# Routing weights of three batches spread over the partitions by DMA through DRAM instead of by matmul

## What was changed

For batches 0 to 2 the transposed weights (plain float32, no longer split in a high and a low part) are copied to RWS, written by four DMAs to a DRAM tensor, and read back by two DMAs that repeat each expert's row over 64 partitions, into buffers that are free by then: two slots of QX for batches 0 and 1, X for batch 2. VectorE multiplies with that copy instead of the bank that TensorE filled. Batch 3 keeps the matmul. In the table of steps the first pick, second pick, weights and transpose of batch 2 move from steps 44, 45, 46 and 48 to 42, 43, 44 and 45. The stores of batches 0 to 2 are issued in the steps of the queue rather than after them.

```diff
--- before.py
+++ after.py
@@ -101,8 +101,8 @@
     "inverse0": [9, 16, 25, 37], "normalise0": [10, 18, 27, 39], "inverse1": [12, 22, 31, None], "normalise1": [14, 24, 33, None],
     "last_normalise": [41, 42],
     "project": [15, 24, 34, 47], "residual": [15, 25, 35, 47], "ln2": [17, 27, 36, 48], "t2": [18, 28, 39, 49],
-    "x2h": [17, 27, 38, 49], "x2l": [18, 28, 39, 49], "logits": [19, 29, 41, 50], "sum": [19, 30, 41, 49], "first_pick": [20, 31, 44, 49], "pick": [22, 32, 45, 50],
-    "weights": [24, 34, 46, 52], "rt": [27, 35, 48, 54],
+    "x2h": [17, 27, 38, 49], "x2l": [18, 28, 39, 49], "logits": [19, 29, 41, 50], "sum": [19, 30, 41, 49], "first_pick": [20, 31, 42, 49], "pick": [22, 32, 43, 50],
+    "weights": [24, 34, 44, 52], "rt": [27, 35, 45, 54],
 
     "wo": [0], "bo": [1], "bias": [1],
 }
@@ -234,11 +234,13 @@
         DM = sb("DM", [P, B, NT]); EX = sb("EX", [P, B, NT]); SM = sb("SM", [P, B, NT])
         W1 = sb("W1", [P, B, NT]); W2 = sb("W2", [P, B, NT])
         RA = sb("RA", [P, B, NT, E]); RB = sb("RB", [P, B, NT, E]); RW = sb("RW", [P, B, NT, E])
-        RHL = sb("RHL", [P, B, NT, RR], F32R)
-        RWT = sb("RWT", [P, B, S], F32R)
+        RHL = sb("RHL", [P, B, NT, RR])
+        RWS = sb("RWS", [P, 2, P])
+        RWT = sb("RWT", [P, S], F32R)
 
         AR = sb("AR", [P, 2, S])
         SL, HID, OUT = XNT, PROB, XN
+        RWX = [QX[:, 1].bitcast(F32), QX[:, 2].bitcast(F32), X[:].rearrange("p b t d -> p b (t d)")]
 
         dring = [ps(f"dring{i}") for i in range(RING)]
         sring = [ps("sring0"), ps("sring1")]
@@ -254,6 +256,8 @@
         d_q = [sem(f"d_q{b}") for b in range(B)]
         d_m = [sem(f"d_m{b}") for b in range(B)]
         d_out = [sem(f"d_out{b}") for b in range(B)]
+        d_rws = [sem(f"d_rws{b}") for b in range(B - 1)]
+        d_rwx = [sem(f"d_rwx{b}") for b in range(B - 1)]
         pool_step = sem("pool_step")
         const_ready = sem("const_ready")
         xb_ready = sem("xb_ready"); rs1_ready = sem("rs1_ready"); rs2_ready = sem("rs2_ready")
@@ -334,6 +338,26 @@
                     sp.dma_start(QX[KR:KR + MR, b % QB, :, P * t:P * t + P].bitcast(F32),
                                  MT[MR * t:MR * t + MR, b % 2].bitcast(F32).unsqueeze(1).to_broadcast([MR, G, P])).then_inc(d_m[b], 16)
 
+            def send_weights(b):
+
+                sp.wait_ge(drained, DRAIN[("rt", b)] + 1)
+                for t in range(NT):
+                    sp.dma_start(spread[b, :, P * t:P * t + P], RWS[RR * t:RR * t + E, b % 2]).then_inc(d_rws[b], 16)
+                sp.wait_ge(d_rws[b], 16 * NT)
+                if b < B - 2:
+                    sp.wait_ge(s_done, CH * (b + 2))
+                else:
+                    sp.wait_ge(xn_ready, NT * B)
+                    sp.wait_ge(xb_ready, B)
+                for half in range(2):
+                    sp.dma_start(RWX[b][FE * half:FE * half + FE],
+                                 spread[b].rearrange("(o c j) s -> j o c s", j=2, o=1)[half].to_broadcast([FE, EC, S])).then_inc(d_rwx[b], 16)
+
+            def send_out(b):
+
+                sp.wait_ge(out_ready, b + 1)
+                sp.dma_start(tok(out, b), OUT[:, b % 2]).then_inc(d_out[b], 16)
+
             sp.dma_start(WGU[:, 0, 0:EC * P].rearrange("d (e f) -> d e f", e=E), w_g.rearrange("e d f -> d e f")).then_inc(d_ffn, 16)
             sp.dma_start(WGU[:, 1, 0:EC * P].rearrange("d (e f) -> d e f", e=E), w_u.rearrange("e d f -> d e f")).then_inc(d_ffn, 16)
             sp.dma_start(WGU[:, 0, EC * P:], s_g).then_inc(d_ffn, 16)
@@ -342,14 +366,16 @@
             sp.dma_start(WD[:, EC, :], s_d).then_inc(d_ffn, 16)
             sp.dma_start(WR[:], w_r).then_inc(d_ffn, 16)
             send_q(1)
-            for now in range(CHUNKS):
+            for now in range(CHUNKS + FFN):
                 for b in due("q", now):
                     send_q(b)
                 for b in due("mt", now):
                     send_max(b)
-            for b in range(B - 1):
-                sp.wait_ge(out_ready, b + 1)
-                sp.dma_start(tok(out, b), OUT[:, b % 2]).then_inc(d_out[b], 16)
+                for b in due("rt", now):
+                    if b < B - 1:
+                        send_weights(b)
+                if now > CHUNKS + FC and (now - CHUNKS) % FC == LAG:
+                    send_out((now - CHUNKS) // FC - 1)
             for half in range(2):
                 tiles = slice(NT // 2 * half, NT // 2 * (half + 1))
                 sp.wait_ge(out_ready, B + half)
@@ -698,7 +724,13 @@
 
             def routing_rows(b):
 
-                v.tensor_tensor(RWT[:, b].rearrange("p (t n) -> p t n", t=NT), full(("rt", b))[:, 0:P].unsqueeze(1).to_broadcast([P, NT, P]),
+                if b < B - 1:
+                    bank = full(("rt", b))
+                    if b == 2:
+                        v.wait_ge(d_rws[0], 16 * NT)
+                    v.tensor_copy(RWS[:, b % 2], bank[:, 0:P]).then_inc(drained, 1)
+                    return
+                v.tensor_tensor(RWT[:].rearrange("p (t n) -> p t n", t=NT), full(("rt", b))[:, 0:P].unsqueeze(1).to_broadcast([P, NT, P]),
                                 TILE[:].unsqueeze(2).to_broadcast([P, NT, P]), ALU.mult).then_inc(drained, 1)
 
             def normalise(b, half):
@@ -778,11 +810,14 @@
                 step(v.tensor_tensor(W2[:, b], EX[:, b], W1[:, b], ALU.mult))
                 mark(v.tensor_tensor(RA[:, b], OH[:, b, 0], over_experts(W1[:, b]), ALU.mult))
                 step(v.tensor_tensor(RB[:, b], OH[:, b, 1], over_experts(W2[:, b]), ALU.mult))
-                step(v.tensor_tensor(RW[:, b], RA[:, b], RB[:, b], ALU.add))
                 if b == 0:
                     v.wait_ge(const_ready, CONST_RHL)
-                step(v.tensor_copy(RHL[:, b, :, 0:E], RW[:, b]))
-                v.tensor_tensor(RHL[:, b, :, E:2 * E], RW[:, b], RHL[:, b, :, 0:E].bitcast(F32), ALU.subtract).then_inc(rhl_ready, 1)
+                if b < B - 1:
+                    v.tensor_tensor(RHL[:, b, :, 0:E], RA[:, b], RB[:, b], ALU.add).then_inc(rhl_ready, 1)
+                    return
+                step(v.tensor_tensor(RW[:, b], RA[:, b], RB[:, b], ALU.add))
+                step(v.tensor_copy(RHL[:, b, :, 0:E].bitcast(F32R), RW[:, b]))
+                v.tensor_tensor(RHL[:, b, :, E:2 * E], RW[:, b], RHL[:, b, :, 0:E], ALU.subtract).then_inc(rhl_ready, 1)
 
             def finish_rows(b):
 
@@ -863,8 +898,13 @@
                 elif c == FC - 1:
                     v.tensor_tensor(HID[:, n % HR], SL[:, n % 2], bank[:], ALU.mult).then_inc(drained, 1)
                 else:
-                    v.wait_ge(rw_done, EC * b + c + 1)
-                    v.tensor_tensor(AR[:, n % 2], SL[:, n % 2], rw_bank[:], ALU.mult).then_inc(ar_ready, 1)
+                    if b < B - 1:
+                        v.wait_ge(d_rwx[b], 32)
+                        weights = RWX[b][:, c]
+                    else:
+                        v.wait_ge(rw_done, c + 1)
+                        weights = rw_bank[:]
+                    v.tensor_tensor(AR[:, n % 2], SL[:, n % 2], weights, ALU.mult).then_inc(ar_ready, 1)
                     v.wait_ge(ar_ready, EC * b + c + 1)
                     v.tensor_tensor(HID[:, n % HR], AR[:, n % 2], bank[:], ALU.mult).then_inc(drained, 1)
 
@@ -1064,7 +1104,7 @@
             def routing_rows(b):
                 pe.wait_ge(rhl_ready, b + 1)
                 bank = drained_bank(("rt", b))
-                pe.transpose(bank[:, 0:P], RHL[:, b].rearrange("p t r -> p (t r)").bitcast(F32), ID[:]).then_inc(filled, 1)
+                pe.transpose(bank[:, 0:P], RHL[:, b].rearrange("p t r -> p (t r)"), ID[:]).then_inc(filled, 1)
 
             def split_product(bank, w, c, b, done):
                 at = slice(P * c, P * c + P)
@@ -1080,14 +1120,13 @@
                     pe.wait_ge(silu_ready, n - 1)
                 split_product(sring[n % 2], 0, c, b, gate_done)
                 split_product(drained_bank(("up", n)), 1, c, b, filled)
-                if c < EC:
-                    m = EC * b + c
-                    if m >= 1:
-                        pe.wait_ge(ar_ready, m)
+                if c < EC and b == B - 1:
+                    if c >= 1:
+                        pe.wait_ge(ar_ready, EC * b + c)
                     else:
                         pe.wait_ge(at_ready, 2 * B - 1)
                     pe.wait_ge(drained, DRAIN[("rt", b)] + 1)
-                    pe.matmul(rw_bank[:], SELE[:, 2 * c:2 * c + 2].rearrange("p e f -> p (e f)"), RWT[:, b], start=True, stop=True).then_inc(rw_done, 1)
+                    pe.matmul(rw_bank[:], SELE[:, 2 * c:2 * c + 2].rearrange("p e f -> p (e f)"), RWT[:], start=True, stop=True).then_inc(rw_done, 1)
 
             def down(n):
                 b, k = n // FC, n % FC
@@ -1215,5 +1254,6 @@
             arrays[f"in{i}_{name}"] = a
             args.append(nc.dram_tensor(f"in{i}_{name}", a.shape, mybir.dt.from_np(a.dtype), kind="ExternalInput").ap())
```

(7 more changed lines are left out.)

## The program it belongs to

```python
# B=4, S=512, D=128; 16 heads of 8; context of 77 tokens; E=8 experts of width F=64, top K=2; one shared expert of width 128
x = x + tanh(g_xattn[0]) * xattn(layernorm(x), ctx_1024, mask)      # softmax attention with W_Q, W_K, W_V, W_O and biases
t = layernorm(x)
logits = t @ Wr + expert_bias
top_v, top_i = top_k(logits, 2)
rw = zeros_like(logits).at[token, top_i].set(softmax(top_v))         # routing weights [tokens, 8]
h = silu(einsum('td,edf->tef', t, Wg)) * einsum('td,edf->tef', t, Wu)
y = einsum('te,ted->td', rw, einsum('tef,efd->ted', h, Wd))
y = y + silu(t @ Sg) * (t @ Su) @ Sd
out = x + tanh(g_ffn[0]) * y
```

## Where the time went without the edit

| | |
|---|---|
| median of 3 runs | 174.01 us (173.66 to 174.47) |
| profiled execution, its own time | 173.65 us |
| its span in the profile | 171.6 us |
| TensorE matmul (PE) busy | 145.7 us, 85% |
| VectorE (DVE) busy | 131.0 us, 76% |
| ScalarE (ACT) busy | 72.3 us, 42% |
| GpSimd (POOL) busy | 41.3 us, 24% |
| chain that ended last | PE 52%, DVE 28%, ACT 9% |
| DMA over the span | 6.90 MB, mean 40 GB/s |

### Profiler output for the unedited kernel

How to read it: one execution, slowest core, us unless ns; L and a number is a source line. 1 busy time by engine, 2 the same in 40 slices (tenths; PEclk the granted TensorE clock), 3 DMA queues, 4 the chain that set the end, 5 groups by cost and what they waited for, 6 DMA issues and landing times.

```text
span 171.6 us, 2310 instructions
## 1 busy us (share of the span) xinstructions
PE 145.7 (85%) x714; PEld 105.7 (62%) x714; DVE 131.0 (76%) x364; ACT 72.3 (42%) x122; POOL 41.3 (24%) x63
## 2 busy tenths in 40 slices
PE   0079975499998799959987899999989989999993
PEld 0055744386765467627654446668778968888893
DVE  4895999399697967974999558538999996985661
ACT  3124789712575253763525355781212122122120
POOL 7619871532009100320043031200002110200000
PEclk9999995559999999999999999999999999999999
DMA  4890214100044102430000200000000010010011
GB/s 110 239 215 2 32 46 107 31 0 4 15 107 100 24 4 54 101 90 2 0 2 0 59 6 0 0 0 0 4 2 0 0 61 4 0 61 2 0 65 61
DMA packets 9451, 6.90 MB, mean 40 GB/s; under 512 B 3979, under 2 KB 7359, under 8 KB 9439
## 3 DMA queue, kind: packets, MB, share of 16 engines
q1 hardware_dynamic: 8719, 6.48, 14.6%
q0 software_dynamic: 288, 0.14, 0.6%
q10 hardware_dynamic: 432, 0.13, 0.3%
HBM read 2.55 MB, written 1.05 MB: 21 GB/s over the span
## 4 chain that ended last, share of the span: by engine, by line
PE 52%; DVE 28%; ACT 9%; issue 6%; DMA 2%; POOL 2%; DVEq 0%; ACTq 0%
PE acc L1033 11%; PE dring L1072 6%; PE sring L1072 6%; DVE MX L675 5%; DVE XN L629 4%; PE sring L1016 4%; PE dring L1115 4%; PE acc L1115 3%; PE dring L998 2%; PE dring L986 2%; ACT KX L504 2%; DVE ST L612 2%; ACT KX L515 2%; DVE RD L718 2%; DVE AR L867 2%
## 5 line engine op out<-in xcount | busy, mean ns | idle before, releaser
L1033 PE MATMUL acc<-PROB,VBD 128*128 128x512 f32 (+1 forms) x80 | 41.4, 599 | 0.0
L1016 PE MATMUL sring<-QX,KX 128*128 128x512 f32 (+1 forms) x48 | 32.8, 712 | 3.1 <-ACT QX L564 2.2
L523 ACT ACTIVATE PROB<-sring 128x512 f32<-128x512 f32 (+1 forms) x40 | 23.5, 595 | 25.8 <-PE sring L1016 25.6
L675 DVE TENSOR_REDUCE MX<-dring 128x6 f32<-128x462 f32 (+1 forms) x48 | 25.7, 578 | 6.4 <-PE dring L998 6.1
L574 ACT ACTIVATE XNT<-sring 128x512 f32<-128x512 f32 x20 | 12.0, 600 | 37.8 <-PE sring L1072 37.8
L998 PEld LDWEIGHTS dring<-KX,QX 96*128 96x128 f32 x80 | 14.9, 218 | 10.3 <-DVE MX L675 4.5
L998 PE MATMUL dring<-KX,QX 96*128 96x308 f32 (+1 forms) x80 | 18.6, 343 | 2.4 <-DVE MX L675 1.2
L1016 PEld LDWEIGHTS sring<-QX,KX 128*128 128x128 f32 (+1 forms) x48 | 9.3, 197 | 15.2 <-issue 10.5
L453 POOL TENSOR_TENSOR EX<-EULER,DM 128x4 f32<-128x4 f32 x4 | 4.0, 1008 | 49.7 <-DVE DM L772 49.7
L867 DVE TENSOR_TENSOR AR<-XNT,acc 128x512 f32<-128x512 f32 x16 | 11.0, 685 | 5.0 <-PE acc L1090 4.8
L1033 PEld LDWEIGHTS acc<-PROB,VBD 128*128 128x128 f32 (+1 forms) x80 | 12.9, 191 | 2.1 <-issue 1.0
(11 more groups left out here) (166 smaller groups left out, 288.7 us busy)
## 6 DMA issues: line engine op xcount, KB each, us to landing
QX<-QH SPq DMA_DIRECT2D x24, 64.0 KB, 2.0
X<-in_x SPq DMA_DIRECT2D x4, 256.0 KB, 4.7
QX<-QL SPq DMA_DIRECT2D x12, 64.0 KB, 2.0
QX<-MT SPq DMA_DIRECT2D x12, 64.0 KB, 2.1
out<-XN SPq DMA_DIRECT2D x3, 256.0 KB, 2.0
WGU<-in_L_ffn_Wg SPq DMA_DIRECT2D x1, 256.0 KB, 5.8
WGU<-in_L_ffn_Wu SPq DMA_DIRECT2D x1, 256.0 KB, 5.9
WD<-in_L_ffn_Wd SPq DMA_DIRECT2D x1, 256.0 KB, 3.0
```

What stands on the lines that cost most here:

```text
L523: act.activation(PROB[0:rows, n % PR], sring[n % 2][0:rows, :], ACT.Exp, scale=DH ** -0.5).then_inc(exp_ready, 1)
L675: v.tensor_reduce(MX[:, b, n // 3, h0:h1], bank[:, 0:(h1 - h0) * LK].rearrange("p (h k) -> p h k", k=LK), AX.X, ALU.max).then_inc(drained, 1)
L1016: last = pe.matmul(sring[n % 2][0:rows, :], KX[:, b % QB, at:at + rows], QX[:, b % QB, g], start=(k == 0), stop=(k == len(parts) - 1))
L1033: last = pe.matmul(acc[(2 * b + half) % 2][:], VBD[0:rows, b % QB, c, half], PROB[0:rows, n % PR], start=(c == 0), stop=(c == NC - 1))
```

## Forecast, written ahead of the run

The prediction took VectorE to bind from 130.3 to 138.5 us, then TensorE. Terms: +1.5 - 0.95 + 0.3 - 0.4 = about +0.4 us, giving 174.4 us; range 172.7 to 175.8 us.

## Measured

New time over old: 1.0199, so slower.

The changed kernel took 178.03 us (median of 4 runs), the kernel before 174.24 us beside it: a ratio of 1.0199, 95% interval 1.0106 to 1.0292. It is slower, by 1.1 to 2.9%, and the time lies outside the range that was given. The times here are medians of all executions, the ratios leave out the executions in the chip's slower state, so a ratio is not the quotient of two medians. The profiled execution of the changed kernel, 176.86 us, was the fastest of its four.

The account below looks back on a forecast made before the run.

Parts of the forecast that it names:

- The stall: At batch 2's transpose, now step 45: TensorE stalls about 3 us, VectorE having 3.7 us to do and TensorE 0.7 us.
- the price of the stall: After batch 2's early transpose: TensorE's lead is gone, VectorE waits about 2.5 us, batch 3's normalisation slips about 1.5 us.
- the slip of batch 3's layer norm: Batch 3's normalisation comes about 1.5 us later, after the small VectorE savings.
- about 2.5 us of waiting on VectorE: Over the two steps after the stall, in VectorE's own bound stretch: it waits about 2.5 us for gate products.
- the savings: In the weights on VectorE: two operations of about 0.2 us go away.
- the 0.95 us for batch 2's spreading products: In the TensorE-bound stretch: four spreading products of batch 2 go away, saving about 0.95 us.
- 0.3 us against them for batch 3's routing: Near the end: batch 3's routing comes closer to the limit, adding 0.3 us.
- The gain of 0.4 us in the attention stage: Batch 0's path in the attention stage: 0.4 us counted as saved on VectorE.
- The transfers: DMA of 1 MB for each batch: should land some microseconds before they are needed.

## Looking back

### Why the prediction was wrong

The prediction was 174.4 us, no change, with a range up to 175.8 us; measured were 178.03 us beside 174.24 us for the kernel before (ratio 1.0199, 1.0106 to 1.0292).

**The main cause.** The change put the transpose of batch 2's weights one step of the list behind the weights themselves, ahead of TensorE's other work. TensorE waited 2.97 us there for VectorE's weights. Behind the wait the granted clock was 0.53 to 0.55 (the level of 1.2 GHz instead of 2.4) for 3.7 us, and VectorE, which is the full engine in this part, then waited 3.50 and 0.97 us for the gate and up products. With the transpose one step later, and nothing else changed, the kernel took 174.34 us, 1.0054 of the kernel before (1.0022 to 1.0087). With batch 2's picks, weights and transpose at their new, earlier steps alone, and all weights still spread by matmul, it took 178.77 us, 1.0263 (1.0192 to 1.0334).

**The stall: right.** The prediction read it from the order of the queue: about 3 us of waiting on TensorE, because VectorE still had a pick, a hidden product (silu times weights times up product) and the weights to do. It was 2.97 us, with some luck in the size: VectorE took 3.93 us instead of 3.7, and TensorE had 0.96 us of work in it instead of 0.7.

**The step that failed first: the price of the stall.** The prediction let TensorE go on at full speed behind the wait and charged 1.5 us for the slip of batch 3's layer norm (about 2.5 us of waiting on VectorE, less savings). The layer norm came 4.58 us later, counted from the first reciprocal of the last attention normalisation. The missing 3.08 us are three terms. The largest is the clock, which the prediction put at nothing: with extra matmuls that kept TensorE busy in the waits, the granted clock stayed 1.00, VectorE's longest wait fell from 3.50 to 2.00 us, and the way from that reciprocal to the end was 1.60 us shorter (ratio 1.0123, 1.0056 to 1.0190, instead of 1.0199; the intervals overlap, so the size rests on the two profiled executions). The Trainium skill, in "TensorE: Matmul & The Clock Gate" (Part 1, "What's actually happening"), says that TensorE's default state is throttled and that activity releases the throttle. The trace agrees: 0.53 to 0.55 behind the idle stretch, 1.00 from 134 us on. The second term is the wait itself: even without the clock's share, VectorE's waits of 2.00 and 0.86 us and another 0.18 us were 0.54 us longer than the 2.5 us that was charged. The third is the savings: from 2.5 to 1.5 us the prediction took 1.0 us off, though it had named only two operations of about 0.2 us. In the changed kernel VectorE waited 4.65 us ahead of the layer norm (3.50, 0.97 and 0.18), and the layer norm came 4.58 us later, so only 0.07 us was saved there; the copy of the transposed weights, 0.28 us, now stands ahead of the layer norm too.

**The second step that failed: the 0.95 us for batch 2's spreading products.** These four matmuls, which had spread the weights over the partitions, lay in a stretch where TensorE was full (14.91 of 15.00 us), so the prediction counted them in full, and set only 0.3 us against them for batch 3's routing. Of the 0.65 us that this leaves, 0.19 us came back behind batch 3's layer norm. The routing of batch 3 on VectorE runs beside it: from the sum of the logits to the transpose of the weights it took 10.20 us with those products and 10.01 us without them, and TensorE, with less to do, waited 0.83 us at that transpose. Two chains of nearly equal length ended together, and shortening one of them is worth the difference. With the DMA route for batches 0 and 1 only, and batch 2's stages at their old steps, eight spreading products fewer gave nothing either (174.61 us, 1.0044, interval 1.0004 to 1.0083): at one up product TensorE waited 1.84 us for VectorE instead of 0.68 us.

**The gain of 0.4 us in the attention stage is not shown.** The prediction took it off for batch 0's shorter weight stage. The first reciprocal of the last normalisation began at 117.10 to 118.60 us in six profiled executions with the shorter weight stage, and at 118.04 us before; the scatter is larger than the term.

**The transfers: right for the steps of the change.** They landed ahead of use (no hidden product had a wait for DMA). That is what the early steps pay for: with batch 2's stages put back to their old steps, the product could use the weights only 9.4 us after the copy and waited 0.79 us for them. That kernel took 175.77 us (1.0106, 1.0054 to 1.0158), but the late weights are the smaller part of it: of 2.02 us lost, 0.59 us arise in batch 3's routing, where the product waits, and 1.42 us ahead of it, behind a wait of 1.83 us on TensorE and a granted clock of 0.50 to 0.56.

### What to carry to other kernels

Before an operation is moved ahead in an in-order queue, count the work between it and what it waits for on the other engine; here one step (0.5% slower instead of 2.0%) made most of the difference. When TensorE is made to wait some microseconds, look at the granted clock behind the wait and add its price (1.60 us here behind a wait of 2.97 us). A saving on a full engine is worth no more than what the next chain beside it allows, so measure that chain in the trace before counting the saving: here batch 3's routing on VectorE took 10.01 us of the 10.20 us that TensorE had taken, and of about 0.95 us saved 0.19 us was left.

### What the runs showed of the hardware that was not expected

- A wait of 1.83 us on TensorE was followed by a granted clock of 0.50 to 0.56 in one profile (the changed kernel with batch 2's stages at their old steps), and a wait of 1.84 us at the same place by 1.00 in another (the same with the DMA route for batches 0 and 1 only). What decided it stays open.
- GpSimd's power function on 128x4 elements took 1.01 us in all four batches before and 1.49 us where VectorE's weight product, started 0.07 us ahead of it, read both inputs from SBUF. The timeline of GpSimd in the changed kernel, batches 1 and 2:

```profile
101.16 1.01 POOL L479 TENSOR_TENSOR EX<-EULER,DM 128x4 f32<-128x4 f32 x1 [7.65 <-DVE DM L804]
127.58 1.49 POOL L479 TENSOR_TENSOR EX<-EULER,DM 128x4 f32<-128x4 f32 x1 [19.48 <-DVE DM L804]
```

The weights waited 0.18 us longer for it. The Trainium skill, in "SBUF — State Buffer" (section "Who interferes with whom"), says that a VectorE instruction with two SBUF inputs contends with a GpSimd instruction that reads SBUF. The trace fits that: 1.01 us in the kernel with the early steps and no DMA, where the same product read one input from PSUM, and 1.01 us for batch 3 with the DMA route and batch 2's stages at their old steps, where the product started 0.71 us after the power function. No run here separates it from other causes.
- The weight product took 0.69 us with its weights in SBUF, as with them in PSUM (0.685 us mean before): moving the operand out of PSUM saved nothing.
